# Reordering the step of a two-layer local attention over five engines

### Which function is being tuned?

```python
def shift_token(t):
    t1, t2 = jnp.split(t, 2, axis=-1)
    t2 = jnp.pad(t2, ((0, 0), (1, 0), (0, 0)))[:, :-1]
    return jnp.concatenate([t1, t2], axis=-1)
...
def local_attention(q, k, v):        # windows of 128, each sees itself and the one before
    ...
    sim = jnp.einsum('bhwid,bhwjd->bhwij', bq, bk)
    ...
    attn = jax.nn.softmax(jnp.where(mask, -jnp.finfo(sim.dtype).max, sim), axis=-1)
    out = jnp.einsum('bhwij,bhwjd->bhwid', attn, bv)
    return out.reshape(b, h, n, d)

def _layer(x, wqkv, qs, ksc, wo, lg, lb, w1, b1, w2, b2):
    ...
    qkv = shift_token(x) @ wqkv
    q, k, v = ...                    # 8 heads of 64
    q = l2norm(q) * qs
    k = l2norm(k) * ksc
    q, k = rotary_xpos(q, k)
    x = x + local_attention(q, k, v).reshape(b, n, INNER) @ wo
    h = layernorm(shift_token(x)) * lg + lb
    a, g = jnp.split(h @ w1 + b1, 2, axis=-1)
    return x + (a * jax.nn.gelu(g, approximate=False)) @ w2 + b2
...
x = x + jnp.tanh(g_xattn[0]) * _L0_xattn_ref(_layernorm(x), ctx_1024, ctx_1024, mask, ...)
x = x + jnp.tanh(g_ffn[0]) * _L0_ffn_ref(_layernorm(x), ...)     # two such layers
```

### Which lines change?

Within a step the same operations are put in another order on all four compute engines. TensorE projects tile t+1's values, not its keys, under the row maxima and exponentials, and projects the keys of tile t+2 at the step's end, where the values stood; the spread of the reciprocal sums, and behind it the normalising and splitting of tile t's attention output, move from the next step to the end of their own. The keys' sum of squares and normalising move ahead of and between the row maxima on VectorE; one piece of the w1 split moves ahead of the queries' inverse norm on GpSimd. Since keys and their transpose share a bank, the key projection now waits for both parts of the earlier keys.

```diff
--- before.py
+++ after.py
@@ -554,16 +554,17 @@
             pool.wait_ge(tab_ready, LAYERS)
             for l in range(LAYERS):
                 for t in range(1, T):
-                    if t == T - 1:
-                        group_rstd(l, 0)
                     if t > 1 or l:
                         invert_k(l, t)
                     rotate_keys(l, t)
+                    if t == T - 1:
+                        group_rstd(l, 0)
+                    if t in (2, 3):
+                        split_w1(l, 2 * t - 4, W1_PIECES)
                     invert_q(l, t)
                     if l and t == 1:
                         split_attn(l, (3,))
                     if t in (2, 3):
-                        split_w1(l, 2 * t - 4, W1_PIECES)
                         split_w1(l, 2 * t - 3, W1_PIECES)
                     if t == 4:
                         split_w2(l)
@@ -713,10 +714,8 @@
 
             def step(l, t):
 
-                if t > 1:
-                    copy_o(l, t - 1)
                 exps(l, t, 0)
-                square_k(l, t + 1)
+                copy_v(l, t + 1)
                 exps(l, t, 1)
                 copy_pT(l, t, 0)
                 copy_pT(l, t, 1)
@@ -725,8 +724,9 @@
                     copy_hT(l, t + 2)
                 round_q(l, t + 1)
                 round_k(l, t + 1)
+                copy_o(l, t)
                 if t + 2 < T:
-                    copy_v(l, t + 2)
+                    square_k(l, t + 2)
 
             def copy_hnT(l, g):
 
@@ -766,11 +766,10 @@
                     copy_hT(l, 2)
                 round_q(l, 1)
                 round_k(l, 1)
-                copy_v(l, 2)
+                square_k(l, 2)
                 for t in range(1, T - 1):
                     step(l, t)
 
-                copy_o(l, T - 2)
                 copy_hnT(l, 0)
                 exps(l, T - 1, 0)
                 exps(l, T - 1, 1)
@@ -918,6 +917,9 @@
                 project(l, t, 0, ps[4], q_proj)
 
             def project_k(l, t):
+                if t > 1 or l:
+                    pe.wait_ge(k_hi, kv_before(l, t))
+                    pe.wait_ge(k_lo, kv_before(l, t))
                 project(l, t, 1, k_bank(t), k_proj)
 
             def project_v(l, t):
@@ -1004,13 +1006,9 @@
 
             def step(l, t):
 
-                if t > 1:
-                    pe.wait_ge(q_hi, q_before(l, t) + 1)
-                    pe.wait_ge(q_lo, q_before(l, t) + 1)
-                    spread_linv(l, t - 1)
                 score(l, t, 0)
                 score(l, t, 1)
-                project_k(l, t + 1)
+                project_v(l, t + 1)
                 if t > 1:
                     pe.wait_ge(on_ready, q_before(l, t - 1) + 1)
                 project_q(l, t + 1)
@@ -1021,16 +1019,19 @@
                     pe.wait_ge(v_ready, kv_before(l, t + 1) + 1)
                     project_out(l, t - 1)
                 weigh(l, t, 0)
+                transpose_q(l, t + 1)
                 if t + 2 < T:
                     if t > 1:
                         transpose_h(l, t + 2, x_attn, q_before(l, t))
                     else:
                         transpose_h(l, t + 2, v_ready, kv_before(l, t + 1) + 1)
-                transpose_q(l, t + 1)
                 transpose_k(l, t + 1)
                 weigh(l, t, 1)
+                pe.wait_ge(q_hi, q_before(l, t + 1) + 1)
+                pe.wait_ge(q_lo, q_before(l, t + 1) + 1)
+                spread_linv(l, t)
                 if t + 2 < T:
-                    project_v(l, t + 2)
+                    project_k(l, t + 2)
 
             def transpose_hn(l, g):
                 if g:
@@ -1081,7 +1082,7 @@
             transpose_h(0, 2, v_ready, kv_before(0, 1) + 1)
             transpose_q(0, 1)
             transpose_k(0, 1)
-            project_v(0, 2)
+            project_k(0, 2)
             for l in range(LAYERS):
                 for t in range(1, T - 1):
                     step(l, t)
@@ -1145,8 +1143,7 @@
                     transpose_k(l + 1, 1)
                 contract(l, 1, 2)
                 if more:
-                    pe.wait_ge(v_ready, kv_before(l + 1, 1) + 1)
-                    project_v(l + 1, 2)
+                    project_k(l + 1, 2)
 
                     pe.wait_ge(x_ready, inputs_ready(l + 1, T - 1))
 
@@ -1432,28 +1429,26 @@
 
             def step(l, t):
 
+                sum_k(l, t + 1)
                 row_max(l, t, 0)
+                normalise_keys(l, t + 1)
+                row_max(l, t, 1)
+                rotate_queries(l, t + 1)
                 if t > 1:
-                    normalise_o(l, t - 1)
-                row_max(l, t, 1)
+                    add_to_state(l, t - 1)
                 if t == T - 2:
                     tile_stats(l, 0, (0, 1))
                     group_var(l, 0)
-                sum_k(l, t + 1)
-                if t > 1:
-                    split_oT(l, t - 1)
-                normalise_keys(l, t + 1)
-                rotate_queries(l, t + 1)
-                if t > 1:
-                    add_to_state(l, t - 1)
+                invert_sums(l, t)
                 sum_q(l, t + 1)
                 if t == T - 2:
                     group_apply(l, 0)
                 if t + 2 < T:
                     split_hT(l, t + 2)
-                invert_sums(l, t)
                 split_q(l, t + 1)
                 split_k(l, t + 1)
+                normalise_o(l, t)
+                split_oT(l, t)
 
             def round_hnT(l, g):
                 width = len(GROUPS[g]) * P
```

### What does the profiler show before the change?

How to read it: one execution, slowest core, us unless ns; L and a number is a source line. 1 busy time by engine, 2 the same in 40 slices (tenths; PEclk the granted TensorE clock), 3 DMA queues, 4 the chain that set the end, 5 groups by cost and what they waited for, 6 DMA issues and landing times.

```text
span 311.1 us, 5483 instructions; the slowest of 8 cores (308.8 to 311.1 us)
## 1 busy us (share of the span) xinstructions
PE 263.6 (85%) x1904; PEld 222.6 (72%) x1904; DVE 205.9 (66%) x624; ACT 151.0 (49%) x360; POOL 164.1 (53%) x155
## 2 busy tenths in 40 slices
PE   0856679596979999879987999979999979997996
PEld 0524476374767777777886999867777767987996
DVE  2047796886667676888478755666868688487361
ACT  2463903334748383837651353566565746811220
POOL 2033770359186868672054358286868783045250
PEclk9979679869999999999997999999999999996999
DMA  7999500000000000005020000430000000000101
GB/s 162 201 306 321 183 19 0 0 1 3 0 2 1 11 0 11 2 11 202 11 76 0 3 0 2 137 135 0 12 1 11 0 10 0 11 10 2 34 1 51
DMA packets 9634, 15.08 MB, mean 48 GB/s; under 512 B 1326, under 2 KB 8123, under 8 KB 9608
## 3 DMA queue, kind: packets, MB, share of 16 engines
q1 hardware_dynamic: 9464, 14.62, 15.7%
q0 software_dynamic: 144, 0.13, 0.4%
HBM read 13.56 MB, written 0.66 MB: 46 GB/s over the span
## 4 chain that ended last, share of the span: by engine, by line
PE 32%; DVE 23%; POOL 21%; issue 14%; DMA 4%; ACT 4%; SPq 1%; POOLq 0%; DVEq 0%; ACTq 0%
PE ps L1056 11%; POOL rn L477 9%; POOL w_lo L508 4%; DMA xq<-x_seq 4%; POOL w_hi L505 3%; PE ps L1066 3%; DVE probs L1379 3%; PE ps L983 3%; PE ps L930 2%; DVE rot L1332 2%; PE ps L1001 2%; DVE rot L1337 2%; PE ps L913 2%; DVE ssum L1317 2%; ACT sq L673 1%
## 5 line engine op out<-in xcount | busy, mean ns | idle before, releaser
L913 PE MATMUL ps<-attn_hi_sb,xT 128*128 128x512 f32 x128 | 48.4, 428 | 1.5 <-DVE onorm L1402 1.5
L477 POOL TENSOR_TENSOR rn<-ssum,minus_half 128x8 f32<-128x8 f32 x21 | 35.7, 1699 | 26.1 <-DVE ssum L1321 25.9
L1379 DVE CUSTOM_DVE_ANT_0 probs<-ps,mask_sb,rn 128x256 f32<-128x256 f32 x80 | 33.7, 479 | 19.9 <-PE ps L956 19.9
L546 POOL TENSOR_TENSOR hidl<-hid,hidh 114x256 fp32r<-114x256 f32 (+3 forms) x24 | 21.2, 884 | 47.3 <-DVE hidh L1477 47.3
L695 ACT ACTIVATE probs<-probs,minus_max 128x256 f32<-128x256 f32 x80 | 39.6, 497 | 12.0 <-DVE minus_max L1379 11.7
L913 PEld LDWEIGHTS ps<-attn_hi_sb,xT 128*128 128x128 f32 x128 | 25.4, 198 | 11.2 <-DVE onorm L1402 4.1
L1056 PE MATMUL ps<-hnTh,w_hi 128*114 128x256 f32 (+3 forms) x96 | 31.2, 325 | 1.1 <-DVE hnTl L1464 1.1
L1056 PE MATMUL ps<-hnTh,w_lo 128*114 128x256 f32 (+3 forms) x96 | 29.9, 311 | 0.0
L1056 PE MATMUL ps<-hnTl,w_hi 128*114 128x256 f32 (+3 forms) x96 | 29.8, 310 | 0.0
L743 ACT ACTIVATE gel<-ps,cols 114x256 f32<-114x256 f32 (+3 forms) x24 | 12.7, 529 | 34.3 <-PE ps L1056 29.6
L930 PE MATMUL ps<-ident,rot 128*128 128x128 f32 x168 | 20.6, 275 | 6.9 <-ACT sq L673 5.8
(11 more groups left out here) (160 smaller groups left out, 677.0 us busy)
## 6 DMA issues: line engine op xcount, KB each, us to landing
attn_w<-wqkv SPq DMA_DIRECT2D x2, 1536.0 KB, 14.5
w_flat<-w SPq DMA_DIRECT2D x2, 1364.0 KB
w_in<-w SPq DMA_DIRECT2D x2, 570.0 KB
xq<-x_seq SPq DMA_DIRECT2D x2, 512.0 KB, 8.1
attn_w<-wo SPq DMA_DIRECT2D x2, 512.0 KB, 9.2
rows<-rows SPq DMA_DIRECT2D x1, 769.0 KB
xw<-xw SPq DMA_DIRECT2D x1, 768.0 KB, 8.2
state<-x_own SPq DMA_DIRECT2D x1, 768.0 KB, 18.6
```

The lines of the kernel that those rows point to most:

```text
L477: pool.tensor_tensor(rn[:, t % 2, c], ssum[:, c], minus_half[:, 0:H], ALU.pow).then_inc(inverted, 1)
L546: pool.tensor_tensor(hidl[0:MW[m], m, 0:width], hid[0:MW[m], m, 0:width], f32(hidh[0:MW[m], m, 0:width]), ALU.subtract).then_inc(hid_lo, 1)
L913: mm = pe.matmul(bank[:, :], xT[:, a, c, at:at + P], wqkv_s[b][:, c, i * INNER:(i + 1) * INNER], start=(c == n == 0), stop=(c == DC - 1 an ...
L1379: dve.tensor_tensor_reduce(out=probs[:, a, i, :], in0=score_of(a, i), in1=mask, scale=rn[:, t % 2, H + h:H + h + 1], scalar=-MASKED, op0=A ...
```

### How fast was the old version?

| | before |
|---|---|
| median of 3 runs | 314.45 us (313.96 to 320.96) |
| profiled execution, its own time | 313.1 us |
| its span on the slowest core | 311.1 us (308.8 to 311.1 over the cores) |
| busy share of the span: TensorE / VectorE / ScalarE / GpSimd | 85% / 66% / 49% / 53% |
| granted TensorE clock, mean of the cores | 0.945 to 0.961 |
| steps 1 to 4, first layer / second layer | about 79 to 142 us / 197 to 258 us |

### What happened to the run time?

Run time went up by 3.6%.

| | before | after |
|---|---|---|
| time against before | 1 | 1.036 (95% interval 1.028 to 1.044) |
| fastest runs | 313.96 us | 325.04 us |
| span of the cores at a clock of 0.93 or more, all executions, median | 310.2 us | 319.6 us |
| first scores of step 1, first layer, median of the 8 cores | 78.9 us | 80.5 us |
| steps 1 to 4, first layer, median of the cores | 61.4 us | 64.9 us |

A forecast was written before the change was run, and what follows sets the result against it. In the attention steps TensorE's order was taken to set the end, so only its waits could be won: 11 - 2.4 - 4 - 1.4 = about 3 us gained, 311.5 us, range 306.5 to 316.

The forecast's parts named there:

- The waits that it named: TensorE's attention-step waits on squared queries, split output and normalised output, with shorter ones: some 11 us of 314, mostly removed.
- the expected net of 8.6 us: Eight attention steps: some 11 us of TensorE's waits won, less 2.4 us for row maxima starting 0.3 us late.
- 2 us a layer for the w2 split: On GpSimd, the next keys' inverse norm comes some 2.5 us late behind the w2 split: 2 us per layer, 4 us.
- The entry of the first layer: At the first layer's start the keys' projection waits for the low part of the keys: 1.4 us lost.
- The way to the other side: Strongest case for slower: eight steps each lose 0.5 us more, w2 wait in full, 318 us; slower by over 2%: 0.07.
- the w2 wait: Next keys' inverse norm, some 2.5 us late behind the w2 split on GpSimd; charged 2 us in each layer.
- the ring: Attention steps bound through keys' low part, projection, squares, inverse norm and row maxima: 0.5 us more in each of eight.

### Why was the prediction wrong?

**The main cause.** The new order puts VectorE's operations between SBUF and SBUF (rounding and splitting the output, clipping the keys' sums) and the keys' inverse norm at the moment when GpSimd splits the feed-forward weights. VectorE stands still during GpSimd's subtraction, and the inverse norm waits behind it in GpSimd's own order. With the second layer's weight load and splits taken away, its four steps fell from 66.0 to 58.7 us, and the kernel's span, on cores that held their clock, from 319.6 to 313.9 us, where the kernel before has 310.2 us. The same taken away from the old order changed nothing (0.998 of its time, interval 0.992 to 1.004). The first layer's share was not taken away by itself; its step 4 shows the same rows (18.9 us, the output's low part 3.90 us long).

**What bounds the steps: right, but the gain was set too large.** The prediction said that only TensorE's waits can be won, about 11 us in all, less 0.3 us in each of eight steps for late row maxima. The waits that it named did go, but for 0.4 us on the squared queries in the second layer. Without the collisions the new order's four steps take 58.7 us against 61.3 before, 2.6 us a layer and some 5 us in both, so the expected net of 8.6 us was too much by 3 us. With no split running the row maxima came 1.7 us after the scores, 0.6 us later than before and not 0.3.

**The step that failed: 2 us a layer for the w2 split.** The prediction saw the queue, that the keys' inverse norm waits behind the w2 split on GpSimd, and priced it at 2 us. The queue is there: with the normalised output kept in PSUM the keys' inverse norm still started only as the w2 subtraction ended, and step 4 took 16.5 us against 14.5 us without the splits. (The clipping of the keys' sums, held up to 1.67 us instead of 0.17, may be part of these 2 us.) The prediction did not see that VectorE itself would stand still. The subtraction for the output's low part took 3.90 us instead of 0.69, the first row maxima of step 4 came 5.0 us after the scores instead of 1.1, and step 4 took 18.6 to 18.9 us on a typical core, so that its cost against 14.5 us is 4 us and not 2. With that operand in PSUM the same subtraction took 0.69 us beside the same GpSimd work, started before it or during it, which shows the operand's place as the condition.

The Trainium skill, SBUF — State Buffer, section Who interferes with whom, says that a VectorE instruction with two SBUF inputs contends with a GpSimd instruction that reads SBUF, and that tensor_reduce never does. The traces agree with both: 3.90 us against 0.69 us for the two-input subtraction, and 0.69 us for the reduction during the w2 subtraction.

The row was there to be read. In the trace of the kernel before, core 5, a like pair overlapped once in the first layer:

```profile
167.77 2.49 POOL L463 TENSOR_TENSOR attn_lo_sb<-attn_w,attn_hi_sb 128x1024 fp32r<-128x1024 f32 x1
...
168.06 2.62 DVE L1464 TENSOR_TENSOR hnTl<-hnT,hnTh 128x384 fp32r<-128x384 f32 x1
```

The same subtraction of that shape took 0.88 us in the second layer, and all eight cores show the same two times within 0.03 us. No term of the prediction charged a VectorE operation for what GpSimd ran beside it.

**What was left out: the w1 split.** No term stood for it, though one of its pieces moved ahead of the queries' inverse norm. In the first layer it held up the rounding of the output (1.71 us instead of 0.43 before step 3), and steps 2 and 3 took 15.3 and 15.8 us, where 14.9 us each is what they took with that operand in PSUM. In the second layer the moved piece also waited for its weights' transfer, 2.6 to 4.9 us on the eight cores, and the inverse norms queued behind; step 2 there took 16.2 to 19.6 us. With the piece put back nothing waited for the transfer and the second layer's step was no longer than the first's, but the kernel was slower still, 1.058 of before, since the two pieces in a row met VectorE's output split and steps 2 and 3 took 16.9 to 17.1 us. The move of the piece was thus worth its price in this order.

**The sum.** Put together from medians of the cores that held their clock: some 5 us gained in the eight steps without splits, 8.5 us lost to the w2 split in two steps of 4, 4 us to the w1 split and its transfer, 1.6 us at the entry and 0.6 us between the layers. That makes a loss of about 9.5 us, beside 9.3 us measured in the spans of such cores. It is an estimate, for the first layer was never run without its splits and is taken to be like the second.

**The entry of the first layer: right.** The keys' projection waiting for the keys' low part was charged 1.4 us (the prediction's own two times, 77.56 and 79.2 us, are 1.6 us apart); it waited 1.46 us, and the first scores began 1.6 us later in the median of the cores (80.5 against 78.9 us). On one core the clock was 0.50 before and behind the wait, and the projection took 2.8 us where 1.75 us was its time in the old order, which no term held.

**What the clock added.** Behind TensorE's 1.6 us wait of step 4 the granted clock was 0.81 and 0.72 in the next two stretches (4.5 and 3.0 us), and twelve output products took 2.5 us instead of 1.6. In steps 2 to 4 of the second layer without the splits the clock stayed 1.00. So part of what a wait costs came after it; this part was not separated by a run of its own.

**The way to the other side.** The prediction's strongest rival was a ring through the keys' low part, projection, squares, inverse norm and row maxima, with the w2 wait paid in full, at 318 us. (Its own terms, 0.5 us in eight steps and 2.5 us instead of 2 in each layer, come to 316.5 us.) The kernel did end on that side, but the ring was not what made it slow: with the w2 split one step later and nothing left out, the ring unchanged, step 4 took 14.5 us in the second layer and 14.9 us in the first.

What stays open: some 3 us outside the eight steps, 1.6 at the entry and 0.6 between the layers, of which the second was not tested, and the rest not placed; and how the cost of step 4 divides between VectorE's standstill and GpSimd's queue.

### What carries over to other kernels?

When a change moves work on one engine, list what the other engines run at the new moment, not only what it waits for: here moves that won 2.6 us a layer on TensorE's waits cost 7.3 us in one layer because GpSimd's long filler work now overlapped VectorE's operations between SBUF and SBUF and stood ahead of inverse norms that TensorE's work hung on. Before moving such an operation look at the slowest execution of its kind in the trace, not at the mean, and see what ran beside it; and keep filler work in front of nothing that the critical path will ask of the same engine. Here an operand kept in PSUM took the operation out of the collision (0.69 us instead of 3.90).

### What did the runs show of the hardware?

- VectorE's subtraction of 128x512 with both inputs in SBUF took 3.90 us beside GpSimd's subtraction and 0.69 us alone; with one input in PSUM 0.69 us beside it. GpSimd was slowed too: its two subtractions took 4.10 us against 3.65 us.
- A VectorE subtraction that had started during one GpSimd instruction was not let through at that one's end: begun at 125.19 us, it ended at 129.09 us, after the rest of a rounding (to 125.63 us), a whole subtraction of 2.95 us and part of the next.
- An operation of 8 numbers a partition between SBUF and SBUF took 1.66 us instead of 0.17 us beside GpSimd's subtraction, and a rounding of 128x512 took 1.71 us instead of 0.43 us, so an operation's size is no measure of what it can hold up.
- TensorE's busy time can hide a wait: in step 4 eight transposes of the probabilities are booked as 1.89 us busy on core 0 at 131.49 us, since they came one by one at the pace of the exponentials, where eight in a row took 1.03 us (core 1, 221.48 us).
